# Graph kernel: loads by even partition counts, 4-column one-hots, ranking steps in PSUM, message sums in own buffers

## What was changed

- The ids (127 whole partitions and a rest) are loaded as partitions 0 to 95, 96 to 111 (`EVEN` = 112), and 112 to 126 on ACT's queue, instead of 127 at once. The edge attributes go as 112 and 15 partitions.
- The one-hots `A` and `B` are laid out as `[columns // 4, values, 4]` instead of `[values, columns]`, so an 8-column histogram group is two halves, and PE reads elements 4 apart instead of 8. `iox` shrinks to 4 columns.
- The constants that `rank0`, `hist1` and `rank1` compare with are an f32 row in a PSUM bank (`bank_steps`), no longer bf16 `iox` in SBUF; `hist0` keeps SBUF.
- `Xs` and `zero` are cleared by POOL at the start; the small constants are made before the ids are waited for; `turned0` and the first two rank rows are stored and loaded before the dump rows are zeroed; `slots` and `zeros` are cleared by POOL; `src` ids are split 56 columns at a time inside the ranking loop; `x` is waited for at step 30.
- The back sums are scanned from `came` (3 buffers) to `total` (2 compact buffers), and stored from there; a load waits for the scan, not for the store.

```diff
+        steps_bank = [psum[7][:, 3 * P:4 * P], psum[1][:, 3 * P:4 * P]]
+
+        def sbuf_steps(n):
+            return iox[:, :, :].unsqueeze(1).to_broadcast([P, n, P, GC])
+
+        def bank_steps(k):
+            return lambda n: steps_bank[k].unsqueeze(1).unsqueeze(3).to_broadcast([P, n, P, GC])
+
         class Hots:
 
 
-            def __init__(self, name, c, low, high, depth, columns):
-                self.low, self.high, self.depth, self.columns = low, high, depth, columns
-                self.A = [sb(f"{name}A{u}", [P, P, columns], BF16, c) for u in range(depth)]
-                self.B = [sb(f"{name}B{u}", [P, NB, columns], BF16, c) for u in range(depth)]
+            def __init__(self, name, c, low, high, depth, columns, steps):
+                self.low, self.high, self.depth, self.columns, self.steps = low, high, depth, columns, steps
+                self.A = [sb(f"{name}A{u}", [P, columns // GC, P, GC], BF16, c) for u in range(depth)]
+                self.B = [sb(f"{name}B{u}", [P, columns // GC, NB, GC], BF16, c) for u in range(depth)]
 
             def make(self, dve, g):
-                u, n, at = g % self.depth, self.columns, slice(g * self.columns, (g + 1) * self.columns)
-                dve.tensor_tensor(self.A[u][:, :, :], self.low[:, at].unsqueeze(1).to_broadcast([P, P, n]), iox[:, :, 0:n], ALU.is_equal)
-                return dve.tensor_tensor(self.B[u][:, :, :], self.high[:, at].unsqueeze(1).to_broadcast([P, NB, n]), iox[:, 0:NB, 0:n],
-                                         ALU.is_equal)
+                u, n, at = g % self.depth, self.columns // GC, slice(g * self.columns, (g + 1) * self.columns)
+
+                def digits(of, values):
+                    return of[:, at].rearrange("p (n c) -> p n c", c=GC).unsqueeze(2).to_broadcast([P, n, values, GC])
+                dve.tensor_tensor(self.A[u][:, :, :, :], digits(self.low, P), self.steps(n), ALU.is_equal)
+                return dve.tensor_tensor(self.B[u][:, :, :, :], digits(self.high, NB), self.steps(n)[:, :, 0:NB, :], ALU.is_equal)
 
             def count(self, pe, g, bank, first, last):
                 for j in range(self.columns):
...
+        class Rows:
+
+
+            def __init__(self, name, c, k):
+                self.k = k
+                self.tile = [sb(f"{name}row{u}", [P, SC * P], I16, c) for u in range(2)]
+                self.came = [sem(f"{name}_rowed{u}") for u in range(2)]
+
+            def sp(self, sp, s, used=None):
+
+                if s >= 2:
+                    sp.wait_ge(used, (s - 1) * SG)
+                part = lows[self.k][s * SC:(s + 1) * SC, :].rearrange("c p -> (c p)").unsqueeze(0)
+                sp.dma_start(self.tile[s % 2][:, :], part.to_broadcast([P, SC * P])).then_inc(self.came[s % 2], 16)
...
+                        pool.memset(Xs[:, :, :], 0.0).then_inc(s_xzero, 1)
+                        pool.memset(zero[:, :], 0.0).then_inc(s_zero, 1)
...
                         for k, ids in enumerate((dst, src)):
+                            whole = ids[0:EFULL * NC].rearrange("(p c) -> p c", c=NC)
+                            sp.dma_start(idso[k][0:96, :], whole[0:96, :]).then_inc(s_ids[k], 16)
                             sp.wait_ge(s_pad, k + 1)
-                            sp.dma_start(idso[k][0:EFULL, :], ids[0:EFULL * NC].rearrange("(p c) -> p c", c=NC)).then_inc(s_ids[k], 16)
+                            sp.dma_start(idso[k][96:EVEN, :], whole[96:EVEN, :]).then_inc(s_ids[k], 16)
                         sp.wait_ge(s_xzero, 1)
                         sp.dma_start(Xs[:, 0:FULL, :], x[0:FULL * P, :].rearrange("(b p) f -> p b f", p=P)).then_inc(s_x, 16)
                         sp.dma_start(Xs[0:N - FULL * P, FULL, :], x[FULL * P:N, :]).then_inc(s_x, 16)
+                        turned0.sp(sp)
+                        for s in range(2):
+                            rows0.sp(sp, s)
                         sp.wait_ge(s_zero, 1)
                         for to in (sums0, sums1, sums2, back2):
                             sp.dma_start(to[ER:ER + P, :], zero[:, 0:to.shape[1]]).then_inc(s_dump, 16)
                         for n in range(4):
                             w = 34
                             sp.dma_start(sums3[ER:ER + P, n * w:(n + 1) * w], zero[:, 0:w]).then_inc(s_dump, 16)
-                        turned0.sp(sp)
-                        sp.wait_ge(s_x, 32)
                         sp.wait_ge(s_dump, 128)
 
                     @block.scalar
                     def _(act):
                         for k, ids in enumerate((dst, src)):
                             act.wait_ge(s_pad, k + 1)
+                            act.dma_start(idso[k][EVEN:EFULL, :], ids[EVEN * NC:EFULL * NC].rearrange("(p c) -> p c", c=NC)).then_inc(s_ids[k], 16)
                             act.dma_start(idso[k][EFULL:EFULL + 1, 0:EPART], ids[EFULL * NC:E].unsqueeze(0)).then_inc(s_ids[k], 16)
...
-                        dve.wait_ge(s_ids[0], 32)
-                        split_ids(dve, link, idso[0][:, :], low32, high32, low[0], high[0])
-                        for g in range(HR):
-                            if g >= 3:
-                                dve.wait_ge(s_hist, g - 2)
-                            hist0.make(dve, g).then_inc(s_hot, 1)
-                            if g == 4:
-                                dve.tensor_copy(lowf[:, :], low32[:, :]).then_inc(s_lowf, 1)
-                        dve.memset(Xs[:, :, :], 0.0).then_inc(s_xzero, 1)
-                        dve.memset(zero[:, :], 0.0).then_inc(s_zero, 1)
...
-                        dve.wait_ge(s_ids[1], 32)
-                        dve.wait_ge(s_lowf, 1)
-                        split_ids(dve, link, idso[1][:, :], low32, high32, low[1], high[1])
+                        dve.wait_ge(s_ids[0], 64)
+                        split_ids(dve, link, idso[0][:, :], low32[:, :], high32[:, :], low[0][:, :], high[0][:, :])
+                        for g in range(HR):
+                            if g >= 3:
+                                dve.wait_ge(s_hist, g - 2)
+                            hist0.make(dve, g).then_inc(s_hot, 1)
+                            if g == 4:
+                                dve.tensor_copy(lowf[:, :], low32[:, :]).then_inc(s_lowf, 1)
+                        dve.wait_ge(s_ids[1], 64)
                         dve.wait_ge(s_hist, HR)
                         node_tables(dve, s_counts, s_sums, link, 0, psum[0][:, 0:NB], psum[2][:, 0:NB], psum[3][:, 0:NB], c1)
...
                     for s in range(SL):
                         u = s % RECS
-                        rank0.sp_row(sp, s)
+                        if s >= 2:
+                            rows0.sp(sp, s, rank0.hot)
                         if s >= RECS:
                             sp.wait_ge(s_put[u], s // RECS * (16 * SC))
                         at = slice(s * SC, (s + 1) * SC)
-                        sp.dma_start(slots[u][0:EFULL, :, 2:RW], ea_v[:, at, :]).then_inc(s_attr[u], 16)
+                        sp.dma_start(slots[u][0:EVEN, :, 2:RW], ea_v[0:EVEN, at, :]).then_inc(s_attr[u], 16)
...
+                    for u in range(RECS):
+                        ins = pool.memset(slots[u][:, :, :], 0)
+                    ins.then_inc(s_zeros, 1)
+                    pool.memset(zeros[:, :, :], 0.0).then_inc(s_zeros, 1)
...
-                    dve.memset(zeros[:, :, :], 0.0).then_inc(s_zeros, 1)
-                    for u in range(RECS):
-                        ins = dve.memset(slots[u][:, :, :], 0)
-                    ins.then_inc(s_zeros, 1)
-                    dve.wait_ge(s_zeros, 2)
+                    link(dve.tensor_copy(steps_bank[0], iof[:, :]))
                     for t in range(GR + 4):
                         if t < GR and t % SG == 0:
                             s = t // SG
+                            if s == 0:
+                                dve.wait_ge(s_zeros, 1)
...
+                        if t < GR and t % (CW // GC) == 0:
+                            at = slice(t * GC, t * GC + CW)
+                            split_ids(dve, link, idso[1][:, at], part32[0][:, :], part32[1][:, :], low[1][:, at], high[1][:, at])
...
+            total = [sb(f"total{u}", [P, BW, D], F32, c) for u in range(2)]
+            t3 = came[0][:, :, :].rearrange("p c w -> p (c w)")[:, 0:NBP * (D + HEADS)].rearrange("p (b w) -> p b w", w=D + HEADS)
...
                     for i in range(BC + 2):
                         if i < BC:
-                            if i >= BR:
-                                sp.wait_ge(s_keptb[i % BR], kept_back(i - BR))
-                            sp.dma_start(came[i % BR][:, :, :], stretch(flow, i)).then_inc(s_came[i % BR], 16)
+                            if i >= 3:
+                                sp.wait_ge(s_scanb, i - 2)
+                            sp.dma_start(came[i % 3][:, :, :], stretch(flow, i)).then_inc(s_came[i % 3], 16)
                         if i >= 2:
                             sp.wait_ge(s_sumsb, i - 1)
```

(81 more changed lines are left out.)

24 lines of the change are left out of this document (9 added, 15 removed).

## The program it belongs to

```python
def reference(x, src, dst, edge_attr_16, ...):
    edge_index = jnp.stack([src, dst])
    h = jnp.maximum(_layernorm(x, axis=-1), 0.0)
    x = x + _L0_gnn_ref(h, W, b, src, dst)           # mean of h[src] by dst, concat, linear, relu
    h = jnp.maximum(_layernorm(x, axis=-1), 0.0)
    x = x + _L1_gnn_ref(h, Wq, Wk, Wv, Wo, edge_index)   # 4-head attention: softmax over the edges of a dst
    h = jnp.maximum(_layernorm(x, axis=-1), 0.0)
    x = x + _L2_gnn_ref(h, edge_index, edge_attr_16, ...)
    # per edge: fwd = mlp([x[dst], x[src], attr]), bwd = mlp([x[src], x[dst], attr]),
    # fwd summed by dst, bwd summed by src, then an mlp per node
    h = jnp.maximum(_layernorm(x, axis=-1), 0.0)
    x = x + _L3_gnn_ref(h, edge_index, w, fc_w, fc_b, bias)  # attention, softmax over the edges of a src
    return x
```

## Where the time went without the edit

| what | us |
|---|---|
| measured time, median of 3 (lowest, highest) | 13708.56 (13700.15, 13712.71) |
| the profiled execution's own time / its span | 13695.65 / 13693.9 |
| POOL busy / PE / DVE / ACT, share of the span | 72% / 41% / 34% / 17% |
| stretch 0 to 38 (id and weight loads): mean busy share of the 16 DMA engines | 0.11 |
| stretch 38 to 345 (histogram of `dst`): PE busy / DVE busy | 289.03 / 241.65 |
| stretch 385 to 2450 (first ranking, scatters): PE / DVE / POOL busy | 1707.97 / 1056.93 / 1581.07 |
| stretch 2640 to 4640 (gathers, second ranking): PE / DVE / POOL busy | 1260.19 / 1053.42 / 1507.65 |
| granted TensorE clock of the three stretches (share of full speed) | 1.00 / 0.53 / 0.73 |
| DMA moved in the stretch 11000 to 11200 (back sums) | 233 to 235 GB/s |

### One profiled run, no edit

One profiled execution on the slowest core, in us unless ns is written; L12 is line 12 of the kernel. 1 busy time (PEld: TensorE's weight loads), 2 busy tenths in 40 slices (PEclk: granted clock), 3 DMA queues, 4 the chain that ended last, 5 costly groups with the idle time before them and its releaser, 6 DMA issues. The chain is left out here.

```text
span 13693.9 us, 94084 instructions
## 1 busy us (share of the span) xinstructions
PE 5626.4 (41%) x26901; PEld 3939.9 (29%) x26901; DVE 4633.8 (34%) x16778; ACT 2301.3 (17%) x6620; POOL 9825.9 (72%) x10211
## 2 busy tenths in 40 slices
PE   8898887166666200000026464555546502000002
PEld 6776665044444100000013232333323301000002
DVE  7655454255555233223310101010010042554443
ACT  0343333044444000000001111111111100000000
POOL 0677777777777677777677777777777747777775
PEclk9555555577777555555555555555555555555555
DMA  0222222222222122222121111111111181222222
GB/s 11 59 59 51 54 50 52 74 57 57 56 52 51 36 56 56 53 53 56 42 34 29 33 27 34 27 34 27 29 32 27 23 164 27 73 69 67 73 73 65
DMA packets 1098080, 685.60 MB, mean 50 GB/s; under 512 B 871584, under 2 KB 1029408, under 8 KB 1088608
## 3 DMA queue, kind: packets, MB, share of 16 engines
q1 hardware_dynamic: 767980, 487.82, 12.7%
q0 software_dynamic: 326560, 191.43, 9.3%
q10 hardware_dynamic: 3028, 0.32, 0.0%
HBM read 373.74 MB, written 305.14 MB: 50 GB/s over the span
## 5 line engine op out<-in xcount | busy, mean ns | idle before, releaser
L572 POOL DMA_INDIRECT rec<-slot,place x1568 | 1585.1, 1011 | 856.4 <-issue 463.4
L933 POOL DMA_INDIRECT got<-table,far x1568 | 1518.6, 968 | 494.7 <-issue 477.5
L1022 POOL DMA_INDIRECT l1got<-table,far x1568 | 1496.2, 954 | 500.7 <-issue 500.7
L1353 POOL DMA_INDIRECT flow<-message,turn x1568 | 1502.8, 958 | 488.7 <-issue 477.8
L1022 POOL DMA_INDIRECT l3got<-table,far x1568 | 1480.7, 944 | 500.3 <-issue 500.3
L1345 POOL DMA_INDIRECT comb<-table,far x1568 | 1480.8, 944 | 477.9 <-issue 477.9
L1118 PE MATMUL banks<-fix_diag,ones 128*128 128x512 f32 x4 | 4.1, 1141 | 4264.9 <-DVE fix_diag L1142 4264.9
L1118 PEld LDWEIGHTS banks<-fix_diag,ones 128*128 128x128 f32 x4 | 1.0, 310 | 4266.1 <-DVE fix_diag L1142 4266.1
L1424 PE MATMUL banks<-ident,comb 128*80 128x128 f32 x1568 | 393.4, 407 | 1897.8 <-DMA comb<-table,far 1897.8
L1378 DVE COPY message<-far 128x56 int32<-128x56 int32 x28 | 7.0, 250 | 3156.8 <-DMA flow<-message,turn 3156.8
L361 PE MATMUL banks<-rank0base,rank0Of 128*128 128x98 f32 x3136 | 1050.0, 441 | 0.0
(11 more groups left out here) (313 smaller groups left out, 13439.2 us busy)
## 6 DMA issues: line engine op xcount, KB each, us to landing
sums<-l3out SPq DMA_DIRECT2D x28, 3808.0 KB, 11.4
rank0row<-lows SPq DMA_DIRECT2D x56, 896.0 KB
rank1row<-lows SPq DMA_DIRECT2D x56, 896.0 KB
sums<-l1out SPq DMA_DIRECT2D x28, 1120.0 KB, 4.5
spread<-zeros SPq DMA_DIRECT2D x126, 224.0 KB
came<-flow SPq DMA_DIRECT2D x14, 1904.0 KB, 22.4
rec<-slot,place POOLq DMA_INDIRECT x1568
got<-table,far POOLq DMA_INDIRECT x1568
```

Source lines behind the costliest of these rows:

```text
L572: pool.indirect_dma_start(rec, bass.IndirectOffsetOnAxis(ap=place[u][:, j:j + 1], axis=0), slots[u][:, j, :], None).then_inc(s_put[u], 16)
L933: pool.indirect_dma_start(got[i % 3][:, j, :], None, table0, bass.IndirectOffsetOnAxis(ap=far[0][:, i * CW + j:i * CW + j + 1], axis=0))\
L1022: pool.indirect_dma_start(self.gots[i % 2][:, j, :], None, self.table, bass.IndirectOffsetOnAxis(ap=far[self.k][:, i * CW + j:i * CW + j + ...
L1353: pool.indirect_dma_start(flow, bass.IndirectOffsetOnAxis(ap=turn[:, at:at + 1], axis=0), message[(i - 1) % 2][:, j, :], None).then_inc(s_ ...
```

## Measured

Faster: a run takes 2.2% less time than it did.

The changed kernel takes 13406.96 us (median of 4 runs, 13397.66 to 13409.98) against 13710.21 us before (4 runs): ratio 0.9779, 95% interval 0.9762 to 0.9796, 303 us less. The profiled execution took 13407.23 us, its span 13405.4 us, 288.5 us less than the span before; the profiled execution of the kernel before (13695.65 us) was shorter than all four timed ones, hence 288.5 and not 303.

| piece, us | before | after | difference |
|---|---|---|---|
| start to first scatter to `rec` | 379.8 | 257.3 | -122.5 |
| first to last scatter | 2061.9 | 1987.7 | -74.2 |
| to the first gather of `got` | 18.1 | 19.6 | +1.5 |
| first to last gather | 1995.2 | 1965.1 | -30.1 |
| to the last scatter to `flow` | 6527.0 | 6539.9 | +12.9 |

What follows compares the result with a forecast made beforehand. POOL's column by column scatters were taken to set the pace, after a setup wait of 378.7 us; terms of -23, -40, -22, -50, -20 and -55 summed to -210 us, giving 13500 us, range 13400 to 13610.

Steps and rivals of the forecast that it cites:

- The ids load: Setup: DVE waits 30.8 us for ids, loaded by few DMA engines; an even split should take some 8 us: -23 us.
- The histogram: Setup: with operands at half the stride PE reads faster, until DVE bounds it: -40 us, the least certain term.
- The rest of the setup: Setup: stores and set-up work taken from the tail, rank rows loaded early, slots loaded evenly: -22 us.
- DVE stays hidden: Ranking: PSUM constants lengthen DVE's step from 3.9 to 4.8 us, still under POOL's 5.2.
- The feared outcome: First ranking: PSUM operands cost DVE twice the estimate, steps about 6 us, time near 13800; slower overall given 0.04.
- Scatters and gathers: Ranking stages: most of the long scatters' 83 us vanishes, -50 us, and -20 us in gathers beside the second ranking.
- dense bf16 work: Ranking: long scatters coincide with DVE's fast bf16 instructions, 83 us in all; PSUM constants should lose that fast rate.
- Back sums: Back sums: compact buffers make stores whole and free load buffers after the scan, cutting POOL's and DVE's waits: -55 us.

## Afterwards

### Why the direction was right and the gain too small

The prediction was 13500 us, 210 less; it became 303 less. Every piece that it named gave time back, and all but the ids' own load gave more than they were allowed. The main cause of the outcome is no single edit. Put back one at a time, the stores of the back sums in whole rows are worth 73 us, the constants in PSUM 67 us, the histogram's layout 65 us and the evenly split loads 21 us, together 226 of the 303 us. In the traces the setup gave 122.5 us, the two stages with ranking 104.3 us, the back sums 76.0 us, and 14.3 us were lost elsewhere, most of them in a stretch that varies between executions.

**The ids load.** Predicted: 127 partitions use few DMA engines, -23 us. DVE got the ids 28.0 us sooner (35.55 to 7.57). With all loads of 127 partitions put back alone, the first scatter moved back 33.2 us and the time rose by 21 us. Of the 33.2 us, 13.8 belong to the first load of edge attributes, which POOL had to wait for, and only 19.5 to the ids: in the changed kernel the histogram starts early and then stops for 11.8 us, since PE waits for ACT, which issues weight loads until 30.1 us. The prediction had no term for that. The kernel before loads the ids of `dst` and then those of `src` on queue q1, the weights on q10; from 2 to 35 us (packets, MB, share of the 16 engines' time):

```profile
q10 hardware_dynamic: 2805, 0.29, 6.1%
q1 hardware_dynamic: 129, 0.80, 6.0%
```

The ids of `dst` took 6.0% of 16 engines for 33 us, one engine's worth; of the 0.11 in the first 38 us the other half were weights. "DMA: Bandwidth & Descriptors" of the Trainium skill, section "Why a DMA increments its semaphore by 16 and not by 1", says just this: the engines used are the largest number up to 16 that divides the outer dimension, so 127 partitions get one; the trace agrees with 6.0%, where one of 16 is 6.25%.

**The histogram, the term most in error: -40 us predicted.** The step was that PE reads faster at half the stride "until DVE bounds it". That held; its size did not. I took DVE's two instructions of a group as 693 + 561 ns, 1.25 us. In the trace successive DVE rows overlap: they start 0.61 and 0.47 us apart, so a group takes 1.08 us, and 196 groups 212 us instead of 246. From the first group to the last it was 285.7 us before and 223.3 after, the stop of 11.8 us included. With the 8-column layout put back alone, the first scatter moved back by 70.5 us and the kernel took 65 us more. PE's speed there was set by how its operands lie in SBUF and not by its clock: eight matmuls take 1.45 us at a granted clock of 1.00 with elements 8 apart, and 0.90 us at 0.57 with elements 4 apart. The note on SBUF's lines in "SBUF — State Buffer" of the Trainium skill, section "Door 1: The DMA port swizzle", has lines of 16 bytes that want at least two hits each for full bandwidth. Bf16 elements 8 apart hit a line once, 4 apart twice, and 1.45 against 0.90 us agrees with that in direction. The same note then calls a step of 8 bf16 elements free; here it was not, and the measurement decides.

**The rest of the setup, -22 us predicted.** The term was for moved stores and clears, early rank rows and evenly split loads of edge attributes. With the histogram's layout put back the first scatter came 70.5 us later, with the loads put back 33.2; that leaves 18.8 of the 122.5 us for the moved work, which was not undone by itself. With the 13.8 us of the edge attributes the term comes to 32.6.

**The ranking: DVE stays hidden.** The prediction priced DVE's one-hots against PSUM so that a step would still end before POOL's. Its 690 ns for 512 elements became 679, and POOL waited for places 17.6 us in all. The feared outcome, steps of 6 us bounded by DVE, did not come: as DVE's instructions got longer, its waits for PE went from 466.5 to 2.5 us.

**Scatters and gathers, -50 and -20 us predicted.** They gave 74.2 and 30.1 us. The prediction read the cause as DVE's "dense bf16 work", and this step was wrong in kind. With the constants in SBUF as f32, where DVE runs as slowly as with PSUM (684 against 679 ns), a scatter takes 1084 ns on average instead of 964, and the kernel 230 us more than the changed one. With bf16 constants in SBUF it takes 993 ns and 67 us more. What matters is that both operands of DVE's instruction come from SBUF; at the fast rate the scatters lengthen less, not more. That moving the constants to PSUM, meant to break up the fast work, also took one operand out of SBUF is what made the term come true: that part was luck. "SBUF — State Buffer" of the Trainium skill, section "SBUF: two separate sides", names such a rule: DVE and GpSimd share a pair of SBUF ports under an exclusive lock, and a DVE instruction with two SBUF inputs takes part in it against a GpSimd operation that reads SBUF. The runs agree in their effect, 1084 against 964 ns with only the memory changed; the lock itself no run shows. The constants explain 46.3 of the scatters' 74.2 us and 26.1 of the gathers' 30.1. The cause of the other 28 us of the scatters is open: putting back the 127-partition loads too left the mean at 994 ns, against 1011 before. The traces only place them. Of the time that scatters take beyond 958 ns each, those beside the one-hots that count `src` have 47.4 us in the kernel before and 24.0 us with constants and loads put back, all others 35.5 and 32.9.

**Back sums, -55 us predicted, 76.0 measured.** The prediction counted DVE's 59.3 us of waits, but not that the last store, cut in the same pieces, also lands late: POOL's wait of 107.9 us, which is the path, shrank by 76.3 to 31.6. It gave two reasons, whole stores and load buffers that come free after the scan. With sums 34 words apart, so that stores are in 128 B pieces while loads still wait for the scan only, all of it was lost: +73 us, POOL's wait 108.1 us, 18.0 us from a store's issue to its landing instead of 6.8. So the second reason gives nothing without the first; whether it adds to it was not tried.

### What to carry to other kernels

Where POOL issues indirect DMAs back to back and sets the pace, look for DVE instructions that read two SBUF operands beside it, and put a constant operand in PSUM if DVE has idle time to pay with: here DVE's one-hots, 54 to 77% longer, cost nothing, and putting the constants back in SBUF cost 67 us. Read an engine's pace from the starts of successive rows, not from the sum of their durations. Keep stores compact in SBUF, and split loads evenly (here 96, 16 and 15 partitions, or 112 and 15, instead of 127): both faults show as rows of the SP queue that take 15 to 26 us to issue. When work starts earlier, look at what else it needs: here 28 us gained on the ids were 19.5 at the first scatter, because ACT was still issuing weight loads.

### What the runs showed of the hardware

- The same DVE comparison of 512 elements takes 420 ns with bf16 constants from SBUF, 684 ns with f32 constants from SBUF and 679 ns with them from PSUM; the mean of the scatters that POOL issues in the same stage is 993, 1084 and 964 ns.
- PE at a granted clock of 0.57 was faster than PE at 1.00, 0.90 against 1.45 us for eight matmuls with 128x98 moving elements, when the elements it read lay 4 instead of 8 bf16 apart.
- A store whose SBUF side is cut into 128 B pieces held the DMA engines to 237 GB/s, where sums that are contiguous in each partition let them move 362 GB/s, the loads between them included.
- A load of 127 partitions of ids kept 6.0% of the time of the 16 DMA engines, one engine's worth, for 33 us; split as 96, 16 and 15 partitions the same ids were there at 7.57 us.
